# First attention layer: one head turned by VectorE blocks and DMA instead of two, three by TensorE, with the output product in the weighing's bank and keys and half of the scores a row ahead

## The edit

Five things change, all in the first layer. The output product is written to `psO[:, 0]`, the bank of the weighed values, instead of a projection bank, so that the key projection no longer waits for the residual sum and the weighing does. The key projection of row r + 2 stands in row r's program. The scores of heads 2 and 3 of row r + 1 stand there too, at its end. Head 1 is no longer turned by VectorE's blocks and DMA but by TensorE, into the one turning bank, and VectorE copies it out (`copy_turned0` with the semaphore `ptv`). The orders of the instructions are new on every engine; on GpSimd the centring of a pair now comes last in a pair's program, and it waits for the gates' product just before it overwrites `xparts`.

```diff
@@ -332,35 +332,34 @@
...
-                sp.wait_ge(S0["blk"], r * 2 + h + 1)
+                sp.wait_ge(S0["blk"], r + 1)
...
-                for h in range(2):
+                for h in range(1):
...
                                  ).then_inc(b_loaded[par], 16)
             def row0(b, k, prv, cur, nxt):
                 r = b * 4 + k
+                if cur and k % 2 == 0 and not (isinstance(b, int) and b * 2 + k // 2 + 2 >= NP):
+                    load_pair(b * 2 + k // 2 + 2, k // 2)
                 if cur:
                     load_turned(r, k % 2, b * 2 + k // 2)
                     store_sums(r, k % 2)
-                if cur and k % 2 == 0 and not (isinstance(b, int) and b * 2 + k // 2 + 2 >= NP):
-                    load_pair(b * 2 + k // 2 + 2, k // 2)
                 if prv and cur and k % 2 == 1 and not (isinstance(b, int) and b * 2 + k // 2 < 1):
                     store_pair(b * 2 + k // 2 - 1, (k // 2 + 1) % 2)
+                if nxt:
+                    store_blocks(r + 1, 0, (k + 1) % 2, b * 2 + (k + 1) // 2 if cur else 0)
                 if cur:
                     spread_sums(r, k % 2)
-                if nxt:
-                    for h in range(2):
-                        store_blocks(r + 1, h, (k + 1) % 2, b * 2 + (k + 1) // 2 if cur else 0)
             sp.wait_ge(setup_done, SETUP_OPS)
             load_pair(0, 0)
@@ -477,30 +480,36 @@
...
+            def pair0(i, par, out, rest, split, sums, center):
                 p = i * 2 + par
-                if first:
-                    center_pair(i, par)
                 if out:
                     normalise_outputs(p * 2 - 4)
-                if first:
+                if rest:
+                    residual_pair(i - 1 + par, 1 - par)
+                if split:
                     split_pair(i, par)
                 if sums:
-                    sum_pair(i - 2 + (par + 1) // 2, (par + 1) % 2)
+                    square_pair(i - 2 + (par + 1) // 2, (par + 1) % 2)
                 if out:
                     normalise_outputs(p * 2 - 3)
-                if rest:
-                    residual_pair(i - 1 + par, 1 - par)
-
-            pair0(0, 0, True, False, False, False)
-            pair0(0, 1, True, False, False, True)
-            pair0(1, 0, True, True, False, True)
-            pair0(1, 1, True, True, True, True)
-            with pool.Fori(2, NP // 2) as i:
+                if sums:
+                    sum_pair(i - 2 + (par + 1) // 2, (par + 1) % 2)
+                if center:
+                    center_pair(i + par, 1 - par)
+
...
@@ -613,7 +622,12 @@
             def turn_probs0(r, h):
                 pe.wait_ge(S0["exp"], (r * NH0 + h) * 2 + 2)
-                wait(pe, S0["pt"], r * 2 + h - 2)
+                if h == 1:
+                    wait(pe, S0["pt"], r * 2)
+                elif h == 2:
+                    wait(pe, S0["ptv"], r + 1)
+                else:
+                    wait(pe, S0["pt"], r * 2 + 1)
                 for t in range(JT):
                     for u in range(JT):
                         last = nc.tensor.transpose(psT0[:, u, t * P:(t + 1) * P],
@@ -623,15 +637,15 @@
             def weigh_values0(r, par, half):
                 pe.wait_ge(S0["pt"], r * 2 + 2)
-                pe.wait_ge(b_loaded[par], half * 32 + 32)
+                pe.wait_ge(b_loaded[par], half * 16 + 16)
                 pe.wait_ge(S0["ve"], r + 1)
-                wait(pe, S0["gate"], r)
+                wait(pe, S0["fin"], r)
                 for m in range(MT):
                     for u in range(JT):
                         for hh in range(HH0):
                             h, lo = m * HH0 + hh, hh * D0
                             o, pt = psO[lo:lo + D0, m, :], pT_sb[:, par * NH0 + h, u, :]
-                            if h < 2:
+                            if h < 1:
                                 o = o.rearrange("p (t s j) -> p s t j", t=JT, j=32)
                                 pt = pT_sb[:, par * NH0 + h].rearrange("p t (s u c) -> p (t s) u c", s=2, u=JT)[
                                     :, :, u].rearrange("p s (t j) -> p s t j", t=JT)
@@ -693,44 +707,42 @@
                 xr2 = [xparts[:, k2 // 2, a, (k2 % 2) * W:(k2 % 2 + 1) * W] for a in range(2)]
                 if nxt and not cur:
                     pe.wait_ge(S0["ln"], 1)
+                    project(1, split0["k"], xr).then_inc(S0["k"], 1)
                     project(0, split0["q"], xr).then_inc(S0["q"], 1)
-                if nxt:
-                    wait(pe, S0["ve"], r + 1)
-                    wait(pe, S0["fin"], r - 1)
-                    project(1, split0["k"], xr).then_inc(S0["k"], 1)
-                if cur:
-                    scores0(r, 1, k % 2)
                 if prv:
                     weigh_values0(r - 1, (k - 1) % 2, (b - (k == 0)) * 2 + (k - 1) % 4 // 2)
-                if cur:
-                    turn_probs0(r, 2)
                 if nxt:
-                    pe.wait_ge(S0["qe"], r + 2)
-                    project(0, split0["g"], xr).then_inc(S0["g"], 1)
                     pe.wait_ge(S0["ke"], r + 2)
-                    scores0(r + 1, 0, (k + 1) % 2)
                     for t in range(JT):
                         for n, (a, c) in enumerate(PARTS):
                             last = mm(psJ0[1][:, t, :], xr[a][:, t * P:(t + 1) * P], split0["v"][:, c, :],
                                       start=(n == 0), stop=(n == 2))
                     last.then_inc(S0["v"], 1)
+                    pe.wait_ge(S0["qe"], r + 2)
+                    scores0(r + 1, 0, (k + 1) % 2)
                 if cur:
-                    turn_probs0(r, 3)
+                    turn_probs0(r, 2)
+                if nxt:
+                    project(0, split0["g"], xr).then_inc(S0["g"], 1)
                 if nxt and two_on:
                     if k2 % 2 == 0:
                         pe.wait_ge(S0["ln"], (b + (k == 2)) * 2 + k2 // 2 + 1)
+                    pe.wait_ge(S0["ve"], r + 2)
+                    project(1, split0["k"], xr2).then_inc(S0["k"], 1)
+                if cur:
+                    turn_probs0(r, 3)
+                if prv:
+                    pe.wait_ge(S0["og"], r)
+                    for m in range(MT):
+                        last = mm(psO[:, 0, :], wrep_sb[:, m, :], og_sb[:, m, :],
+                                  start=(m == 0), stop=(m == MT - 1))
+                    last.then_inc(S0["out"], 1)
+                if nxt:
+                    scores0(r + 1, 1, (k + 1) % 2)
+                    turn_probs0(r + 1, 1)
+                if nxt and two_on:
                     pe.wait_ge(S0["ge"], r + 2)
                     project(0, split0["q"], xr2).then_inc(S0["q"], 1)
-                if prv:
-                    if nxt:
-                        pe.wait_ge(S0["ve"], r + 2)
-                    else:
-                        pe.wait_ge(S0["fin"], r - 1)
-                    pe.wait_ge(S0["og"], r)
-                    for m in range(MT):
-                        last = mm(psJ0[1][:, 0, :], wrep_sb[:, m, :], og_sb[:, m, :],
-                                  start=(m == 0), stop=(m == MT - 1))
-                    last.then_inc(S0["out"], 1)
             each_row(pe, H, 4, row0)
@@ -840,17 +852,17 @@
             def exponentials0(r, h, par):
                 act.wait_ge(S0["max"], r * NH0 + h + 1)
-                if h < 2:
-                    wait(act, S0["blk"], r * 2 + h - 1)
+                if h == 0:
+                    wait(act, S0["blk"], r)
                 else:
-                    wait(act, S0["t"], r * 2 + h - 3)
+                    wait(act, S0["t"], r * 3 + h - 3)
                 for t in range(JT):
                     nc.scalar.activation(p_sb[:, h, t, :], psS0[h][:, t, :], ACT.Exp,
                                          bias=nmax[:, par, 2 * h + t:2 * h + t + 1], scale=-1.0,
                                          accum_out=rsum[:, par, 2 * h + t:2 * h + t + 1]).then_inc(S0["exp"], 1)
             def copy_turned0(r, h, par):
-                act.wait_ge(S0["t"], r * 2 + h - 1)
+                act.wait_ge(S0["t"], r * 3 + h)
                 wait(act, S0["av"], r - 1)
                 nc.scalar.activation(pT_sb[:, par * NH0 + h], psT0, ACT.Copy).then_inc(S0["pt"], 1)
@@ -872,30 +884,33 @@
                 par = (k + 1) % 2
                 def high_queries(r, par):
                     act.wait_ge(S0["q"], r + 1)
+                    nc.scalar.activation(qk_sb[:, par, 0], psJ0[0], ACT.Copy, scale=-SCALE0).then_inc(S0["qh"], 1)
+
+                def high_keys(r, par):
+                    act.wait_ge(S0["k"], r + 1)
                     wait(act, S0["s"], r * NH0 - NH0)
-                    nc.scalar.activation(qk_sb[:, par, 0], psJ0[0], ACT.Copy, scale=-SCALE0).then_inc(S0["qh"], 1)
+                    nc.scalar.activation(qk_sb[:, par, 2], psJ0[1], ACT.Copy).then_inc(S0["kh"], 1)
                 if nxt and not cur:
+                    high_keys(0, 0)
```

(86 more changed lines are left out.)

## The computation

```python
x = x + L0(_gn(x))          # _gn: group norm, 32 groups along the last axis
x = x + L1(_gn(x))          # 8 heads of width 32, 128 rows of 256 tokens
def L0(pair_rep):
    x = (pair_rep - mu) * rsqrt(var + EPS) * ln_w + ln_b    # over all channels, rows, columns
    q, k, v = proj(wq), proj(wk), proj(wv)                  # (heads, 64, rows, 256)
    g = sigmoid(proj(wg_w) + wg_b)
    bias = einsum('hc,bcij->bhij', wb, x)
    scores = einsum('bhcij,bhcik->bhijk', q, k) * scale + bias[:, :, None, :, :]
    o = g * einsum('bhijk,bhcik->bhcij', softmax(scores), v)
    return einsum('oc,bcij->boij', wrep_w, o) + wrep_b
```

## The kernel as it stood

| | |
|---|---|
| time, median of 3 | 4872.82 us (4864.18 to 4877.9) |
| profiled execution | 4868.96 us, span 4867.2 us |
| PE busy | 4214.4 us, 87% |
| PEld busy | 3116.1 us, 64% |
| DVE busy | 3963.3 us, 81% |
| ACT busy | 3618.2 us, 74% |
| POOL busy | 2476.4 us, 51% |
| HBM read, written | 443.75 MB, 208.67 MB |

### Profiler output for the unedited kernel

One profiled execution on the slowest core, in us unless ns is written; L12 is line 12 of the kernel. 1 busy time (PEld: TensorE's weight loads), 2 busy tenths in 40 slices (PEclk: granted clock), 3 DMA queues, 4 the chain that ended last, 5 costly groups with the idle time before them and its releaser, 6 DMA issues.

```text
span 4867.2 us, 139844 instructions
## 1 busy us (share of the span) xinstructions
PE 4214.4 (87%) x39172; PEld 3116.1 (64%) x39172; DVE 3963.3 (81%) x12527; ACT 3618.2 (74%) x11400; POOL 2476.4 (51%) x2207
## 2 busy tenths in 40 slices
PE   4547888888888888888888888999999999999999
PEld 0005555555555555555555556888888888888887
DVE  6667878788877887887788876888888888888888
ACT  3336777777777777777777776888888888888887
POOL 2006666666666666666666663333333333333333
PEclk8679999999999999999999998999999999999999
DMA  8875555555555555555555553444444444444443
GB/s 328 320 280 160 190 187 184 188 185 188 184 186 188 189 184 189 185 187 185 185 188 189 184 177 87 106 106 108 104 106 106 106 107 105 105 106 106 106 107 92
DMA packets 780179, 787.35 MB, mean 162 GB/s; under 512 B 108272, under 2 KB 607344, under 8 KB 780144
## 3 DMA queue, kind: packets, MB, share of 16 engines
q1 hardware_dynamic: 780144, 786.93, 52.2%
HBM read 443.75 MB, written 208.67 MB: 134 GB/s over the span
## 4 chain that ended last, share of the span: by engine, by line
PE 57%; DVE 16%; issue 12%; ACT 7%; DMA 3%; SPq 2%; DVEq 1%; ACTq 1%; POOL 1%; POOLq 0%
PE ps L749 10%; PE ps L648 9%; PE ps L598 7%; PE ps L687 7%; ACT p_sb L848 7%; PE ps L664 5%; PE ps L609 5%; DVE ps L1036 5%; DVE prod L1054 4%; PE ps L619 3%; PE ps L797 3%; PE ps L785 3%; DVE nmax L1036 3%; DVE x L1128 2%; DMA abuf<-in_ln_b_dram 1%
## 5 line engine op out<-in xcount | busy, mean ns | idle before, releaser
L1036 DVE CUSTOM_DVE_ANT_0 ps<-ps,nbias 128x256 f32<-128x256 f32 x4096 | 1638.6, 452 | 518.4 <-PE ps L598 300.1
L848 ACT ACTIVATE p_sb<-ps,nmax 128x256 f32<-128x256 f32 x2048 | 951.4, 478 | 318.1 <-DVE nmax L1036 318.1
L837 ACT ACTIVATE p_sb<-ps,nmax 128x256 f32<-128x256 f32 x2048 | 962.5, 482 | 245.9 <-DVE nmax L1036 238.6
L1054 DVE STREAM_TRANSPOSE prod<-p_sb 128x256 f32<-128x256 f32 x1024 | 592.7, 618 | 142.3 <-ACT p_sb L848 142.3
L439 POOL TENSOR_TENSOR xln<-x_in,mean_r 128x512 f32<-128x512 f32 x128 | 163.2, 1275 | 958.7 <-DMA b_in<-in_ln_b_dram 665.1
L648 PE MATMUL ps<-ident_sb,p_sb 128*128 128x128 f32 x4096 | 615.0, 273 | 0.0
L1036 DVE DVE_READ_ACCUMULATOR2_ANT nmax<- 128x1 f32 x4096 | 581.7, 142 | 0.0
L1096 DVE SCALAR_TENSOR_TENSOR qk_sb<-ps,qk_sb 128x512 f16<-128x512 f32 x768 | 519.5, 676 | 15.6 <-ACT qk_sb L876 9.8
L638 PE MATMUL ps<-pT_sb,v_sb 128*64 128x256 f32 x4096 | 498.5, 385 | 1.1 <-issue 1.1
L514 POOL TENSOR_TENSOR ya<-ya,mean_r 128x512 f32<-128x512 f32 x128 | 164.5, 1285 | 647.3 <-DMA ya<-x_dram 641.6
L648 PEld LDWEIGHTS ps<-ident_sb,p_sb 128*128 128x128 f32 x4096 | 479.7, 141 | 12.2 <-ACT p_sb L837 0.4
(11 more groups left out here) (143 smaller groups left out, 9662.4 us busy)
## 6 DMA issues: line engine op xcount, KB each, us to landing
turned_dram<-prod SPq DMA_DIRECT2D x512, 256.0 KB, 2.8
pT_sb<-turned_dram SPq DMA_DIRECT2D x512, 256.0 KB, 3.0
stacked<-qk_sb SPq DMA_DIRECT2D x2048, 64.0 KB, 2.0
prod<-sums_dram SPq DMA_DIRECT2D x512, 128.0 KB, 3.2
x_in<-in_x_dram SPq DMA_DIRECT2D x128, 256.0 KB, 2.7
w_in<-in_ln_w_dram SPq DMA_DIRECT2D x128, 256.0 KB, 2.9
b_in<-in_ln_b_dram SPq DMA_DIRECT2D x128, 256.0 KB, 4.0
x_dram<-x SPq DMA_DIRECT2D x128, 256.0 KB, 2.3
```

What stands on the lines that cost most here:

```text
L837: nc.scalar.activation(p_sb[:, h % 4, t, :], psS[h % 2][:, t, :], ACT.Exp, bias=nmax[:, par, 2 * h + t:2 * h + t + 1], scale=-1.0, accum_o ...
L848: nc.scalar.activation(p_sb[:, h, t, :], psS0[h][:, t, :], ACT.Exp, bias=nmax[:, par, 2 * h + t:2 * h + t + 1], scale=-1.0, accum_out=rsum ...
L1036: last = v.tensor_tensor_reduce(bank[:, t, :], bank[:, t, :], nbias[:, h, t, :], 1.0, BIG, ALU.add, ALU.min, nmax[:, par, 2 * h + t:2 * h ...
L1054: last = v.transpose(blocks[:, h, :, t, :].rearrange("p (i u) j -> p i u j", u=JT), p_sb[:, h, t, :].rearrange("p (u j i) -> p i u j", u=J ...
```

## A guess before measuring

The prediction took a loop through one turning bank to bound the first layer: 9.6 us plus hand-overs, about 10.0 a row, over about 255 rows nothing to 50 us more, second layer unchanged. It expected 4885 us, range 4770 to 4970.

## Measured

Faster: a run takes 2.3% less time than it did.

| | before | after |
|---|---|---|
| time, median | 4868.5 us (4863.95 to 4877.9, 4 runs) | 4756.55 us (4750.79 to 4763.35, 4 runs) |
| ratio to before | | 0.9768 (0.9747 to 0.979) |
| span of the profiled execution | 4867.2 us | 4748.8 us |
| one row of the first layer | 9.92 us | 9.48 us |
| TensorE a row: busy, idle | 8.27, 1.65 us | 8.74, 0.74 us |

A forecast was written before the change was run, and what follows sets the result against it.

The forecast's parts named there:

- What bound the kernel before: First layer, row of 9.9 us: no engine full; TensorE idles 1.23 us before the key projection, 0.40 before the turns.
- the third turn: First layer, TensorE: one more turn a row, about 0.5 to 0.65 us, making TensorE's work about 8.7 us a row.
- The ring: First layer, one turning bank: head 1's turn must wait until ScalarE has copied head 3; one round is one row.
- the size of the ring: First layer: the links from head 1's turn to the copy of head 3 take 9.6 us, about 10.0 with hand-overs.
- four hand-overs: First layer, passing work between links of the loop: 0.05 to 0.2 us each, bringing 9.6 us to about 10.0.
- the rival: First layer: shorter loop, TensorE's 8.7 us plus half a microsecond idle sets a 9.3 us row, 4720 us; faster 0.36.

## Afterwards

### Why the prediction was wrong

The prediction said about 4885 us, no change or a little slower; the time was 4756.55 us, 112 us faster and below the low end of 4770.

The main cause of the outcome: the output product's new bank and the new orders (keys and half of the scores a row ahead, turns further behind the scores that feed them) take away waits that are worth 288 us, and turning head 1 on TensorE gives back 176 of them. With the bank and the orders but head 1 left on its old way the kernel took 4580.24 us against 4868.38 before, and TensorE's idle time in a row fell from 1.65 to 0.56 us; with everything, 4756.55. Of the 288 us the bank alone brought 59 (4809.5 us); the other 229 came with the orders, on top of the bank. Of the 176 us, 115 hang on the place of one VectorE instruction: with the copy of head 1 moved behind the next minima (VectorE's bias-and-minimum steps of heads 2 and 3) the kernel took 4641.5 us. What the other 61 are was not tested. Head 1's way in the old order, without the rest, was not tried, and the keys, the scores and each engine's order were not parted from each other.

Point by point:

- **What bound the kernel before** was named rightly: no engine is full, and TensorE waits 1.23 us a row for the residual sum. The prediction gave no price for this wait by itself. It is worth much less than 1.23 us a row: the output product's new bank alone brought 59 us (4809.5 us), since the wait before the turns then grew from 0.40 to 1.39 us a row, behind VectorE's program order. Nor did it price the new orders without the third turn, which is where most of the gain lies.
- **The ring** of waits through the one turning bank that the prediction found (turn of head 1, VectorE's copy, four minima, VectorE's low part of the keys, values, scores, turn of head 2, ScalarE's copy, four exponentials, gates, copy of head 3, and again the turn) is what sets the row. The timeline shows each link following the last, and moving one instruction, VectorE's copy, so that the four minima leave the ring cut the row from 9.48 to 9.04 us.
- **The step that failed is the size of the ring.** The prediction took the four minima (1.5 us) and the four exponentials (1.84) from start to start, but the other instructions at their durations; that made 9.6 us, and then "four hand-overs of 0.05 to 0.2 us bring it to about 10.0". From start to start one round is 9.44 us (9.48 on average). Reading each link as the distance between two starts: VectorE's copy takes 0.61 us, not 0.69, since the next instruction starts before the copy ends; ScalarE's copy 0.50, not 0.60; the exponentials 1.80, not 1.84; the gates 0.71, not 0.84; values and scores 0.76 each, not 0.8. That is 0.43 us less. The hand-overs between engines add only about 0.25 (turn to copy 0.69 against 0.65 put in, on either engine; low keys to values 0.75 against 0.67; copy of head 3 to turn 0.69 against 0.60), and the four minima are 1.48. So the hand-overs were less than the overlaps: minus 0.2 us instead of plus 0.4, and half a microsecond on 256 rows is about the difference between the forecast and the measured time. The Trainium skill, in "ScalarE: Activation LUTs", section "What ACT_TABLE_LOAD costs", says that ScalarE's activations one behind the other overlap by about 93 ns; the trace agrees (a copy of 0.60 us that starts at 1699.12 is followed by an exponential at 1699.62, 0.10 us before its end). The prediction counted the copy to its end.
- **The range and the rival.** An error of 0.3 us on a row of 10 was stated, and the outcome lies 0.5 away. The way to be faster was told half rightly: hand-overs and overlaps that make the ring shorter than its sum, so that TensorE's 8.7 us with half a microsecond of idle time sets a row at 9.3 us (the two make 9.2), 4720 us. The ring was shorter, but it still set the row, with TensorE idle for 0.74 us. A faster kernel was given 0.36 and should have had more, since the timeline of the kernel before already shows instructions that begin before the one in front has ended; here the second one begins 0.09 us before the end of the first:

```profile
1704.00 0.69 DVE L1096 SCALAR_TENSOR_TENSOR qk_sb<-ps,qk_sb 128x512 f16<-128x512 f32 x1
...
1704.60 0.68 DVE L1062 SCALAR_TENSOR_TENSOR gr_sb<-th_sb,ps 128x512 f32<-128x512 f32 x1
```

- **The cost of the third turn** was put at 0.5 to 0.65 us of TensorE, and TensorE's work at about 8.7 us a row; with the change it does 0.47 us more a row (8.27 to 8.74 us), so the work was sized rightly. TensorE's idle time fell by 0.91 us a row, and the difference of the two is the gain of 0.44 us.

### What to carry to other kernels

When no engine is full, as here, find the ring of waits that leads from one row to the same point of the next, and size it by distances from start to start, engine by engine, not by durations with hand-overs on top. A wait that is taken away is worth only what the next link behind it leaves: the bank alone brought 59 us, of a wait of 1.23 us on each of 256 rows. And where an engine works in the order of its program, an instruction that waits for a late product belongs behind work that is ready: moving one copy behind four minima brought 115 us.

### What was not expected of the hardware

The way through DRAM was not what held the kernel before. The kernel with two heads by blocks and the bank and orders of the change moves the same blocks as before in shorter rows, 210 GB/s in the stretch from 1000 to 2000 us against 187 before, and is the fastest of all at 4580.24 us. Of these kernels, TensorE waits for a transfer only there: the weighing waits 26.0 us in that stretch for turned blocks, 0.23 us a row. In the kernel before it was GpSimd that waited for transfers, 263.3 us for the normalisation's input (`b_in`), and TensorE's projections did not wait for the rows that GpSimd normalises.
